# Other order of work on five engines in the three-group loop of a fused graph and feed-forward kernel

## The edit

Nothing is computed otherwise; instructions stand at other places in the program of each engine. TensorE: slot numbers, rows and turned slots come one to three candidates later in T0 and T1, and the transposes of the S0 indices at T1 candidate 6 instead of 3; function and output products move. ScalarE: the one-hots of T1 stand ahead of the six lines of chunk 0, and gate and gelu of a chunk are split. VectorE: steps and slot selections move, the last selection of a group moves from T3 of the iteration before into T0 of its own, and `closed` is made in `slots_of`. GpSimd: the last merge of a group stands ahead of the next pair.

```diff
--- before.py
+++ after.py
@@ -1243,9 +1243,9 @@
                 for g in range(NG + 2):
                     m0 = (g - 2) * NC
                     if g >= 2:
-                        pair(m0)
                         if g >= 3:
                             close(m0 - 1)
+                        pair(m0)
                         pair(m0 + 1)
                     if g + 1 < NG:
                         candidates_of(g + 1)
@@ -1347,9 +1347,9 @@
                         last = pe.transpose(BZ[j][:, c * P:(c + 1) * P], T[h % 2][j][:, c * P:(c + 1) * P], ident[:, :])
                     last.then_inc(z_turned, 1)
 
-                FUNCTIONS = {("T0", 4): (0, 1), ("T0", 6): (0, 0), ("T1", 5): (1, 1), ("T1", 7): (1, 0),
-                             ("T2", 0): (2, 1), ("T2", 2): (2, 0), ("T3", 0): (3, 1), ("T3", 2): (3, 0)}
-                OUTS = {("T0", 6): 2, ("T1", 4): 3, ("T2", 3): 0, ("S1", 5): 1}
+                FUNCTIONS = {("T0", 6): (0, 1), ("T1", 1): (0, 0), ("T1", 7): (1, 1), ("S0", 1): (1, 0),
+                             ("T2", 2): (2, 1), ("T2", 4): (2, 0), ("S1", 7): (3, 1), ("T3", 1): (3, 0)}
+                OUTS = {("T0", 3): 2, ("T1", 3): 3, ("S0", 6): 0, ("S1", 4): 1}
 
                 def beside(g, name, k):
 
@@ -1367,13 +1367,13 @@
                         elif c < 2 and g >= 2:
                             out_matmuls(m0 + c, c, g - 2)
                     if g >= 1 and g <= NG:
-                        if at == ("T0", 3):
+                        if at == ("T0", 4):
                             slot_numbers(g - 1)
-                        elif at == ("T0", 7):
+                        elif at == ("T1", 0):
                             slot_rows(g - 1)
-                        elif at == ("T1", 0):
+                        elif at == ("T1", 3):
                             slots_turned(g - 1)
-                        elif at == ("T1", 3):
+                        elif at == ("T1", 6):
                             pe.wait_ge(bm_read, (g - 1) * FILLS + F_XT)
                             turn_onehots(("S", g - 1, 0))
 
@@ -1472,13 +1472,18 @@
                                 last = act.activation(dst, Z[c], ACT.Relu, bias=HO[:, i - 1, c:c + 1], scale=HW[:, i - 1, c:c + 1])
                             last.then_inc(lined, 1)
 
-                    def functions(c):
+                    def gate_of(c):
                         if g < 2:
                             return
                         m = m0 + c
                         act.wait_ge(fn_summed[1], m + 1)
                         wait(act, gated, m - 1)
                         act.activation(gate[m % 2], BFN[1][:, :], ACT.Tanh, bias=bgh[:, c:c + 1], scale=0.5).then_inc(tanh_ready, 1)
+
+                    def gelu_of(c):
+                        if g < 2:
+                            return
+                        m = m0 + c
                         act.wait_ge(fn_summed[0], m + 1)
                         wait(act, merged, m - 1)
                         act.activation(gelu[m % 2], BFN[0][:, :], ACT.Gelu, bias=PT[:, bc_at + c:bc_at + c + 1]).then_inc(gelu_ready, 1)
@@ -1486,19 +1491,19 @@
                         act.activation(gate[m % 2], gate[m % 2], ACT.Identity, bias=half[:, 0:1], scale=0.5).then_inc(gate_ready, 1)
 
                     slots = 1 <= g <= NG
+                    onehots(("T", g, 1))
                     if g >= 2:
                         act.wait_ge(z_ready, (g - 1) * G4)
-                    lines(0, 0, 2)
-                    onehots(("T", g, 1))
-                    lines(0, 2, ENTRIES)
+                    lines(0, 0, ENTRIES)
                     if g >= 1:
                         normalised(g + 1)
-                    functions(0)
+                    gate_of(0)
+                    first(("T", g, 1))
                     if slots:
                         act.wait_ge(bm_filled, (g - 1) * FILLS + F_ROWS + 1)
                         act.copy(YO, BM[:, 0:YW])
                         act.copy(taken[:, 2 * (g - 1):2 * g], BM[:, P:YW]).then_inc(bm_read, 1)
-                    first(("T", g, 1))
+                    gelu_of(0)
                     if slots:
                         act.wait_ge(bm_filled, (g - 1) * FILLS + F_SLOTT + 1)
                         act.copy(slotT, BM[:, :]).then_inc(bm_read, 1)
@@ -1508,10 +1513,11 @@
                     else:
                         onehots(("T", g, 2))
                     lines(1, 4, ENTRIES)
-                    functions(1)
+                    gate_of(1)
                     if slots:
                         first(("S", g - 1, 0))
                         onehots(("T", g, 2))
+                    gelu_of(1)
                     lines(2, 0, 3)
                     first(("T", g, 2))
                     if slots:
@@ -1519,14 +1525,16 @@
                     else:
                         onehots(("T", g, 3))
                     lines(2, 3, ENTRIES)
-                    functions(2)
+                    gate_of(2)
+                    gelu_of(2)
                     if slots:
                         onehots(("T", g, 3))
                     lines(3, 0, 3)
                     first(("T", g, 3))
                     onehots(("T", g + 1, 0))
                     lines(3, 3, ENTRIES)
-                    functions(3)
+                    gate_of(3)
+                    gelu_of(3)
                     if slots:
                         act.wait_ge(bm_filled, (g - 1) * FILLS + F_XT + 1)
                         wait(act, fn_summed[0], (g - 1) * NC)
@@ -1629,13 +1637,12 @@
                     dve.wait_ge(min_ready, h * G4 + G4)
                     dve.tensor_tensor(opened, rest[h % 2].rearrange("p (j k) -> p j k", j=G4)[:, :, 0], YE[h % 2][:, :, P + 1],
                                       ALU.is_gt).then_inc(open_ready, 1)
-                    dve.wait_ge(open_ready, h + 1)
-                    dve.tensor_scalar(closed, opened, 1.0, -FAR, ALU.subtract, ALU.mult)
 
                 def slots_of(h):
                     dve.wait_ge(bm_filled, h * FILLS + F_SLOT + 1)
                     dve.scalar_tensor_tensor(PMALL[:, h * G4:(h + 1) * G4], BM[:, 0:G4], 1.0, opened, ALU.add,
                                              ALU.mult).then_inc(bm_read, 1)
+                    dve.tensor_scalar(closed, opened, 1.0, -FAR, ALU.subtract, ALU.mult)
                     dve.wait_ge(bm_read, h * FILLS + F_SLOT + 1)
                     for j in range(G4):
                         dve.tensor_scalar(slotm[j], coli[:, :], PMALL[:, h * G4 + j:h * G4 + j + 1], None,
@@ -1650,15 +1657,13 @@
                     if r == 1:
                         dve.max(resto[:, 8 * h:8 * h + 8], YO[:, 0:P])
 
-                STEPS_AT = {("T0", 4): (0, 0), ("T0", 6): (0, 1), ("T1", 5): (0, 2), ("T1", 7): (0, 3), ("S0", 3): (1, 0),
-                            ("S0", 5): (1, 1), ("T2", 4): (1, 2), ("T2", 6): (1, 3), ("S1", 3): (2, 0), ("S1", 5): (2, 1),
-                            ("T3", 2): (2, 2), ("T3", 4): (2, 3), ("T3", 6): (3, 0)}
-                SELECT_AT = {"S0": 0, "T2": 1, "S1": 2, "T3": 3}
+                STEPS_AT = {("T0", 7): (0, 0), ("T1", 1): (0, 1), ("T1", 5): (0, 2), ("T1", 7): (0, 3),
+                            ("S0", 3): (1, 0), ("S0", 5): (1, 1), ("S0", 7): (1, 2), ("T2", 4): (1, 3), ("T2", 6): (2, 0),
+                            ("S1", 3): (2, 1), ("S1", 5): (2, 2), ("T3", 1): (2, 3), ("T3", 3): (3, 0), ("T3", 5): (3, 1)}
+                SELECT_AT = {"S0": (1, 0), "T2": (1, 1), "S1": (1, 2), "T0": (0, 3)}
 
                 def iteration(g):
                     slots = 1 <= g <= NG
-                    if slots:
-                        open_tokens(g - 1)
                     for name in ("T0", "T1", "S0", "T2", "S1", "T3"):
                         b = (name[0], g if name[0] == "T" else g - 1, int(name[1]))
                         for k in range(8):
@@ -1666,19 +1671,21 @@
                                 maximum(b, k)
                             if (name, k) in STEPS_AT:
                                 step(g, *STEPS_AT[name, k])
+                            if slots and (name, k) == ("T0", 0):
+                                open_tokens(g - 1)
                             if slots and (name, k) == ("T0", 5):
                                 slots_of(g - 1)
-                            if slots and (name, k) == ("T1", 2):
+                            if slots and (name, k) == ("T1", 3):
                                 slot_candidates(g - 1, 0)
-                            if slots and (name, k) == ("T1", 4):
+                            if slots and (name, k) == ("T1", 6):
                                 slot_candidates(g - 1, 1)
-                            if name in SELECT_AT and k < SELECT_PARTS:
-                                select(g + 1, SELECT_AT[name], k)
+                            if name in SELECT_AT and k < SELECT_PARTS and (g >= 1 or name != "T0"):
+                                ahead, j = SELECT_AT[name]
```

(2 more changed lines are left out.)

## The computation

```python
def _L1_ffn_ref(x, Wt, bt, sl_cvx, of_cvx, sl_ccv, of_ccv, alpha, Wc, bc, Wg, bg, Wd, bd):
    ...
    s = jax.nn.sigmoid(alpha)
    def blk_fn(xx):
        t = jnp.max(xx[:, None, :] + Wt[None, :, :], axis=-1) + bt
        z = t[:, :, None]
        cvx = jnp.max(z * sl_cvx[None] + of_cvx[None], axis=-1)
        ccv = jnp.min(z * sl_ccv[None] + of_ccv[None], axis=-1)
        return s * cvx + (1.0 - s) * ccv
    trop = jax.lax.map(blk_fn, xb).reshape(T, FFN)
    classical = jax.nn.gelu(xf @ Wc + bc, approximate=False)
    g = jax.nn.sigmoid(xf @ Wg + bg)
    fused = g * trop + (1.0 - g) * classical
    out = fused @ Wd + bd
```

## Baseline

| | before |
|---|---|
| time, median of three runs | 1786.52 us |
| the profiled execution: time, span | 1789.56 us, 1787.6 us |
| busy over the whole span: TensorE (PE) | 1449.3 us (81%) |
| VectorE (DVE) | 1328.6 us (74%) |
| ScalarE (ACT) | 969.3 us (54%) |
| GpSimd (POOL) | 397.4 us (22%) |
| `maximum` (L1603) into EX, M and work tiles, idle before them | 57.1, 52.2 and 16.9 us |
| one `maximum`, mean | 743 to 746 ns |
| one `step` (L1616), mean | 896 to 1004 ns |

### Its profile

How to read it: one execution, slowest core, us unless ns; L and a number is a source line. 1 busy time by engine, 2 the same in 40 slices (tenths; PEclk the granted TensorE clock), 3 DMA queues, 4 the chain that set the end, 5 groups by cost and what they waited for, 6 DMA issues and landing times. The chain is left out here.

```text
span 1787.6 us, 23847 instructions
## 1 busy us (share of the span) xinstructions
PE 1449.3 (81%) x6990; PEld 806.1 (45%) x7073; DVE 1328.6 (74%) x2954; ACT 969.3 (54%) x1454; POOL 397.4 (22%) x316
## 2 busy tenths in 40 slices
PE   1693899999997957788788887887887888888874
PEld 1472466666654733334334434443443444344442
DVE  4588644444443778798898898888888888888875
ACT  1571233323324633667667666666667667576665
POOL 1000000000000100032332333323323323232346
PEclk9796899999998989999999999999999999999986
DMA  6110000000000000000000000000000000000000
GB/s 169 36 53 7 1 1 0 0 0 0 0 0 1 0 1 1 1 1 6 1 6 7 1 7 7 1 7 7 1 6 6 1 7 3 4 7 1 6 6 13
DMA packets 27419, 17.11 MB, mean 10 GB/s; under 512 B 3242, under 2 KB 25018, under 8 KB 27322
## 3 DMA queue, kind: packets, MB, share of 16 engines
q1 hardware_dynamic: 25210, 11.75, 2.4%
q10 hardware_dynamic: 2112, 4.19, 0.9%
HBM read 11.74 MB, written 4.19 MB: 9 GB/s over the span
## 5 line engine op out<-in xcount | busy, mean ns | idle before, releaser
L1288 PE MATMUL ps<-WP,work 128*128 128x512 bf16 x2221 | 578.2, 386 | 79.6 <-DVE work L1603 61.9
L1288 PEld LDWEIGHTS ps<-WP,work 128*128 128x128 bf16 x2304 | 209.8, 99 | 373.6 <-issue 116.8
L819 ACT ACTIVATE work<-ps,c,sc 128x512 f32<-128x512 f32 x128 | 99.7, 779 | 246.5 <-PE ps L775 246.4
L844 DVE SCALAR_TENSOR_TENSOR work<-ps,nc,WB 128x512 f32<-128x512 f32 x128 | 95.9, 750 | 154.7 <-PE ps L780 151.9
L1603 DVE SCALAR_TENSOR_TENSOR EX<-ps,work,EX 128x512 f32<-128x512 f32 x224 | 167.0, 746 | 57.1 <-PE ps L1288 48.3
L1603 DVE SCALAR_TENSOR_TENSOR M<-ps,work,M 128x512 f32<-128x512 f32 x224 | 167.0, 746 | 52.2 <-PE ps L1288 43.7
L1603 DVE SCALAR_TENSOR_TENSOR work<-ps,work 128x512 f32<-128x512 f32 x240 | 178.3, 743 | 16.9 <-ACT work L1443 6.5
L1234 POOL TENSOR_TENSOR work<-work 128x512 f32<-128x512 f32 x64 | 82.5, 1289 | 438.0 <-DVE work L1616 438.0
L1429 ACT ACTIVATE work<-ps,work 128x1024 bf16<-128x1024 bf16 x96 | 106.7, 1111 | 104.5 <-PE ps L1268 104.5
L787 PEld LDWEIGHTS ps<-Wo,work 128*128 128x128 f32 x1024 | 132.9, 191 | 60.8 <-issue 45.9
L1472 ACT ACTIVATE EX<-EX,HO,HW 128x512 f32<-128x512 f32 x192 | 144.2, 799 | 0.0
(11 more groups left out here) (298 smaller groups left out, 2251.2 us busy)
## 6 DMA issues: line engine op xcount, KB each, us to landing
work<-in_adj_dram SPq DMA_DIRECT2D x16, 256.0 KB, 2.8
out_dram<-work SPq DMA_DIRECT2D x16, 256.0 KB, 2.3
W<-in_L_ffn_W_dram SPq DMA_DIRECT2D x2, 512.0 KB
Wo<-in_L_ffn_Wo_dram SPq DMA_DIRECT2D x1, 512.0 KB
WtS<-in_L_ffn_Wt_dram SPq DMA_DIRECT2D x1, 256.0 KB
Wc<-in_L_ffn_Wc_dram SPq DMA_DIRECT2D x1, 256.0 KB
Wg<-in_L_ffn_Wg_dram SPq DMA_DIRECT2D x1, 256.0 KB
Wd<-in_L_ffn_Wd_dram SPq DMA_DIRECT2D x1, 256.0 KB
```

Source lines behind the costliest of these rows:

```text
L819: act.activation(h1[e % 2], PS[1 + e % 2][:, :], ACT.Relu, bias=c1[:, e:e + 1], scale=sc1[:, e:e + 1]).then_inc(h1_ready, 1)
L844: dve.scalar_tensor_tensor(h2[e % 2].rearrange("p (t n) -> p t n", n=P), PS[3 + e % 2][:, :].rearrange("p (t n) -> p t n", n=P), nc2[:, e: ...
L1288: last = pe.matmul(PS[u % CB4][:, :], OHT[q % 2][:, k * P:(k + 1) * P], WP[:, part, :], start=(part == 0), stop=(part == 2))
```

## Forecast, written ahead of the run

VectorE and TensorE were taken to bind the loop; waits of 2.84 + 0.98 + 0.74 = 4.6 us less 1.4 leave 3.2 us in 16 iterations: 1786.5 - 51 = 1735 us, range 1708 to 1770 us.

## Measured

Run time went down by 4.2%.

The changed kernel takes 1712.70 us (median of four runs, 1711.67 to 1713.59) against 1786.38 us of the kernel before (four runs, 1785.63 to 1788.94): a ratio of 0.9582, 95% interval 0.9570 to 0.9594, 73.7 us less.

The account below looks back on a forecast made before the run.

Parts of the forecast that it names:

- VectorE and TensorE bind each other, and VectorE's idle time decides.: In the loop, over 274 us VectorE is busy 239.21 and TensorE 226.48; VectorE's 8.7 us idle per iteration decides.
- T0: the 2.84 us wait for candidate 4 goes: In T0, VectorE's 2.84 us wait for candidate 4, behind TensorE's 2.13 us stop at the slot numbers, is won.
- The selection's share: In T0, the last selection, including two searches of 0.28 us each, moves into VectorE's wait for candidate 4.
- T1: TensorE's 2.79 us stop at the transposes: In T1, VectorE's late candidates, 0.98 and 0.74 us, come from TensorE's 2.79 us stop; three more candidates ahead give it work.
- New small waits take back 1.4 us: In T3, lacking its filler, and at earlier output products, new waits cost 1.4 us of 4.6, leaving 3.2 per iteration.
- The way to the other side: S0 one-hots late, VectorE idles at T1 candidate 7 and S0; 1 us beyond the 4.6 gives about 1802 us; slower 0.10.

## Looking back

### Why the prediction was right, and where it was off

The main cause: VectorE, which works through the candidates of each batch, no longer waits for them. Its waits per iteration fell from 5.87 to 1.93 us, 3.94 of the 4.90 us by which an iteration of the loop became shorter (68.38 to 63.48 us, means of 12 iterations in the middle of the loop; 1786.4 to 1712.7 us in all). Three moves carry this together, as the kernels with one of them undone show: the later places of the slot work in T1 (undone alone, 1772.7 us), the last selection in T0 (1743.1 us) and the later steps (1733.0 us). What undoing costs is in part TensorE's clock, which then falls to half in T1 or T0 again. With the steps undone, iterations without a fall took 63.85 to 64.19 us and those with one 65.31 to 68.47 us.

- *VectorE and TensorE bind each other, and VectorE's idle time decides.* Right: no maximum became shorter (743 to 745 ns), and VectorE's idle time gave 57.7 us of the 75.8 us in the profiled span.
- *T0: the 2.84 us wait for candidate 4 goes, since candidate 4 stands ahead of the slot numbers, the one-hot bank is emptied before the lines, and the last selection fills the wait.* The wait fell to 0.30 us. The selection's share was read rightly: with it put back into T3, VectorE waited 1.93 us in T0 and S1 with T3 were 1.9 us longer. The other two shorten the wait as well, but they do not pay: with the old order of one-hots, lines and slot numbers put back, T0 waited 1.59 us, yet the kernel took 1703.2 us, 9 us less than the changed one. With the one-hots first, ScalarE idles 0.77 us for the transposes and is late at the first maximum of T1, where VectorE then waits 1.43 instead of 0.42 us; and the four slot masks take 1.90 instead of 0.88 us.
- *T1: TensorE's 2.79 us stop at the transposes makes VectorE wait 0.98 and 0.74 us, and three more candidates ahead of them hide it.* Right for the 0.74 us, which are gone. The 0.98 us were misread: that wait ended at 1230.33 us, and TensorE's timeline has the 2.79 us stop only after it.

```profile
1228.93 0.66 PE L1315 MATMUL ps<-ident,work 128*128 128x128 f32 x4 [0.30 <-ACT work L1500]
1229.42 2.10 PE L1288 MATMUL ps<-WP,work 128*128 128x512 bf16 x9
1234.32 0.61 PE L1268 MATMUL ps<-identb,work 128*128 128x128 bf16 x8 [2.79 <-issue]
```

Candidate 1, the first three of the nine products at 1229.42 us, came late because the turned slots (L1315) stood ahead of it. The change moves those behind candidate 3, but at the same place VectorE now waits 1.43 us for ScalarE. T1's waits fell only from 2.31 to 1.50 us.
- *New small waits take back 1.4 us, so 3.2 us per iteration remain.* The size came out, by luck. VectorE's waits in the three iterations of the kernel before without a fall of the clock were 5.07 us on average, against 1.93 us in the changed kernel, 3.1 us less. But the estimate had no rows under it, and it looked for the new waits in T3 and at the output products: S1 and T3, without their filler, got none (0.04 us), and the new wait is the 1.43 us for ScalarE. The sum came out at 51 instead of 73.7 us because two terms were missing from it: VectorE's instructions became 0.96 us shorter per iteration, and the falls of the clock went, 0.78 us per iteration. The later steps stand in no term either.
- *Left out: TensorE's clock.* In the kernel before, TensorE fell to half its clock after its stops of 2.1 to 2.8 us, in T0 in 3 and in T1 in 6 of 12 iterations; iterations without a fall took 67.60 us, 0.78 us less than the mean, so the falls cost some 12 us. In the changed kernel there is none in T0 or T1. That an idle TensorE is the cause was tested: in the kernel of 1703.2 us, moving one output product so that TensorE idles 2.13 instead of 1.03 us, with its next work only 0.15 us later, brought falls in 7 of 12 iterations instead of none. T0 then took up to 12.98 instead of 11.30 us in the same kernel, and the kernel 1728.0 instead of 1703.2 us; about half of that is the falls, the rest the place of the product itself.
- *The way to the other side: slot rows and one-hots come late and VectorE idles at the end of T1 and in S0.* Not there: the waits in S0 and T2 fell from 0.50 to 0.09 us. ScalarE's lateness shows at the start of T1 instead, in the 1.43 us, and it was far too small to outweigh the rest.

The shorter instructions are steps and casts (0.67 and 1.03 us less per iteration); the slot masks became 0.91 us longer. All three are long only where an instruction of GpSimd runs beside them, though not always there. In the 12 iterations of the kernel before and of the changed kernel every cast over 0.4 us (21 and 11) and every step over 1 us (36 and 24) overlaps an instruction of GpSimd, and none that runs alone is that long. The cast here takes 0.17 us elsewhere (kernel before):

```profile
1233.08 1.13 DVE L1572 CAST work<-work 128x8 bf16<-128x8 uint32 x1
1232.92 1.26 POOL L1220 TENSOR_TENSOR work<-M,mwrow 128x512 f32<-128x512 f32 x1
```

The slot masks took 1.90 us from 1184.65 us on in the changed kernel, with an addition of GpSimd beside them from 1185.19 us; with the old order of the one-hots that addition had ended 2.4 us ahead of them, and they took 0.88 us. The Trainium skill ("SBUF — State Buffer", section "SBUF: two separate sides") says that VectorE and GpSimd share a port pair that one of them holds for a whole instruction, where VectorE's instruction is in a two-port mode or has two inputs in SBUF; the trace agrees as far as the times coincide, and the maxima, with one input in PSUM, are never long, though 180 and 205 of them overlap GpSimd. No run here took GpSimd's work away, so this cause is argued, not shown.

What stays open is why the parts do not add up. The selection alone gave 14 us, the slot places alone 6 us, a T0 half (selection, steps, GpSimd's order) 7 us and a T1 half (slot places, ScalarE's order, function products) 8 us, but the two halves with the remaining small moves 58 us (1728.0 us), and 83 us (1703.2 us) with one output product moved as well. A part of it is shown: with one half alone TensorE still stops in the other stretch, and the clock then falls there in 11 or 12 of 12 iterations instead of 3 or 6. For the T0 half that is six more falls in 12 iterations, each worth 1.3 to 1.6 us by the kernel before, some 0.7 us per iteration or 12 us in all. For the T1 half the one iteration without a fall took 66.95 us and the others 68.25 to 68.49 us; if that one is typical, its falls cost some 20 us, against some 12 us in the kernel before. The T0 half also made S0 and T2 longer by 1.5 us, of which the moved step explains 0.7; the rest was not isolated.

### What to carry to other kernels

Where two engines feed each other through a few banks, move work that is ready anyhow into the stop of either, and look at both: after stops of 2.1 to 2.8 us TensorE's clock fell to half in many iterations here, so that a stop was paid a second time after it. Judge such a reordering as a whole, and then undo its parts one by one in the finished kernel: alone on the old kernel two parts gave 6 and 14 us whose removal from the finished kernel cost 60 and 30 us, and one part of this good change was a loss. A cost found by undoing a part can itself be a second effect, as with the clock here, so compare the iterations with and without it. A wait that the profile puts down to one engine should be laid beside the timelines of all engines that the instruction waits for.

### What the runs showed of the hardware

TensorE's clock fell in the middle of a loop in which it is busy over 80% of the time: after idle times of 2.13 and 2.79 us the granted clock was 0.50 (1.2 GHz), but not after each of them: in one kernel it stayed at 1.00 after 2.13 us in one iteration and fell after the same 2.13 us in another, and fell in 7 of 12 iterations in all. The length of the stop just before does not tell by itself whether a fall comes: in the changed kernel T1's stops of 1.57 and 1.78 us were followed by none in 12 iterations, while in S1 and T3 the clock fell in 3 of 12, within some 2 us after a stop of 1.34 us. Those falls, with a mean clock of 0.90 in the stretch, left its length unchanged at 17.68 us; VectorE's waits there were 0.17 us at most.
